# Bias of an embedding by a matmul, and two new orders of work in the attention stages of a one-core language-model tower

**Profile.** How to read it: one execution, slowest core, us unless ns; L and a number is a source line. 1 busy time by engine, 2 the same in 40 slices (tenths; PEclk the granted TensorE clock), 3 DMA queues, 4 the chain that set the end, 5 groups by cost and what they waited for, 6 DMA issues and landing times.

```text
span 1855.9 us, 30118 instructions
## 1 busy us (share of the span) xinstructions
PE 1596.6 (86%) x10087; PEld 850.8 (46%) x10149; DVE 1295.9 (70%) x2170; ACT 886.8 (48%) x1870; POOL 711.3 (38%) x1026
## 2 busy tenths in 40 slices
PE   5888979879897998979988888988989889898985
PEld 3344444445444444444444444444444444544542
DVE  5678676676766767667775768757677586767754
ACT  3254544445444454444554445454454545445453
POOL 3336162452515435053351625425153261624322
PEclk9899999999998999989999999999999999999987
DMA  7435152441515335152441524424163341524010
GB/s 260 121 91 142 37 154 72 132 114 60 151 47 149 97 94 142 39 148 86 112 133 53 137 69 131 114 87 131 40 163 88 111 125 39 154 74 114 13 35 23
DMA packets 145233, 189.39 MB, mean 102 GB/s; under 512 B 11904, under 2 KB 104384, under 8 KB 145088
## 3 DMA queue, kind: packets, MB, share of 16 engines
q1 hardware_dynamic: 129672, 137.04, 25.9%
q0 software_dynamic: 15360, 50.34, 9.9%
q10 hardware_dynamic: 56, 0.00, 0.0%
HBM read 123.25 MB, written 64.09 MB: 101 GB/s over the span
## 4 chain that ended last, share of the span: by engine, by line
DVE 36%; PE 25%; ACT 17%; issue 15%; DMA 4%; POOL 1%; DVEq 0%; SPq 0%; ACTq 0%; POOLq 0%
DVE catB L1056 6%; DVE catT L1061 5%; DVE xn L1158 3%; DVE bst L1071 3%; ACT dec L916 3%; DVE hbuf L1078 2%; PE mma L261 2%; PE mmc L261 2%; PE mma L262 2%; PE mma L263 2%; PE mmc L263 2%; PE mmc L262 2%; PE mmb L261 2%; DVE amax L1161 2%; DVE hbuf L1148 2%
## 5 line engine op out<-in xcount | busy, mean ns | idle before, releaser
L1061 DVE SCALAR_TENSOR_TENSOR catT<-catB,catT 128x512 f16<-128x512 f32 x180 | 171.1, 950 | 106.1 <-ACT catT L867 106.1
L458 POOL TENSOR_SCALAR_AFFINE_SELECT dec<-dec 128x512 f32<-128x512 f32 x64 | 44.2, 691 | 513.2 <-ACT dec L916 512.6
L1056 DVE STREAM_TRANSPOSE catB<-catq 128x512 f32<-128x512 f32 x180 | 196.9, 1094 | 0.6 <-DMA catq<-cat_scr 0.6
L261 PE MATMUL mmb<-wo,oT 128*128 128x512 f16 x196 | 93.1, 475 | 114.4 <-DVE oT L1143 114.4
L261 PE MATMUL mma<-wt,catT 128*128 128x512 f16 x384 | 150.7, 393 | 5.3 <-DVE catT L1052 2.1
L262 PE MATMUL mma<-wt,catT 128*128 128x512 f16 x384 | 150.1, 391 | 0.0
L263 PE MATMUL mma<-wt,catT 128*128 128x512 f16 x384 | 149.5, 389 | 0.0
L261 PE MATMUL mmc<-wt,catT 128*128 128x512 f16 x384 | 146.3, 381 | 2.1 <-DVE catT L1052 2.1
L867 ACT ACTIVATE catT<-catB 128x512 f16<-128x512 f32 x180 | 111.5, 620 | 74.5 <-DVE catB L1056 74.5
L263 PE MATMUL mmc<-wt,catT 128*128 128x512 f16 x384 | 146.2, 381 | 0.0
L262 PE MATMUL mmc<-wt,catT 128*128 128x512 f16 x384 | 146.2, 381 | 0.0
(11 more groups left out here) (325 smaller groups left out, 4841.1 us busy)
## 6 DMA issues: line engine op xcount, KB each, us to landing
cat_scr<-cat SPq DMA_DIRECT2D x60, 768.0 KB, 3.2
catq<-cat_scr SPq DMA_DIRECT2D x240, 192.0 KB
cumb<-cum_scr SPq DMA_DIRECT2D x64, 256.0 KB, 3.8
out_dram<-obuf SPq DMA_DIRECT2D x64, 256.0 KB, 2.0
k32T<-in_L_tok_W_dram SPq DMA_DIRECT2D x8, 256.0 KB, 6.5
cat<-n_L_tok_ngram_table_dram,idx_now POOLq DMA_INDIRECT x128, 3.6
vs<-in_L_tok_W_dram SPq DMA_DIRECT2D x4, 256.0 KB, 8.1
cat<-L_tok_unigram_table_dram,idx_now POOLq DMA_INDIRECT x64, 4.6
```

The lines of the kernel that those rows point to most:

```text
L261: nc.tensor.matmul(mm, act_hi, w_hi_, start=first, stop=False)
L1056: V.transpose(catB_slot(c, g).rearrange("p (q m i) -> p m q i", q=KD, m=4), catq[:, c % 2, :, g, :].rearrange("p m (j q) -> p m q j", q=KD ...
L1061: V.scalar_tensor_tensor(catT[:, g, 1, :], catB_slot(c, g), SW, catT[:, g, 0, :], ALU.mult, ALU.subtract).then_inc(cat_lo[g], 1)
```

**Timings so far.**

| what | value |
|---|---|
| median time of three runs | 1852.82 us |
| time of the profiled execution | 1857.61 us |
| span of its profile | 1855.9 us |
| TensorE busy | 1596.6 us, 86% of the span |
| VectorE busy | 1295.9 us, 70% |
| ScalarE busy | 886.8 us, 48% |
| GpSimd busy | 711.3 us, 38% |
| one projection stage, 863.3 to 902.5 us | 39.2 us; TensorE 37.03, VectorE 26.28 busy; clock 1.00 |
| the attention stage after it, 902.5 to 970.7 us | 68.2 us; TensorE 59.60, VectorE 52.65, ScalarE 34.46, GpSimd 41.92 busy; clock 0.95 |
| bias pass on VectorE (line 1066) | 64 of 0.68 us, 43.7 us |
| block transposes on VectorE (line 1056) | 180 of 1.09 us, 196.9 us |
| low halves of the embedding on VectorE (line 1061) | 180 of 0.95 us, 171.1 us |

**Reference program.**

```python
concat = [unigram_table[x], ngram_table[hash2(x)], ngram_table[hash3(x)]]     # 3 x 512
out = concat @ W + b                                                          # 1536 x 512
h = out * rsqrt(mean(out * out) + 1e-6) * norm_w

q, k, v = silu(ln(h) @ Wq), silu(ln(h) @ Wk), ln(h) @ Wv                      # 4 heads of 128
ld = log_sigmoid(ln(h) @ Wf)
o = decayed causal linear attention(q, k, v, ld)                              # with a running state
h = h + (o * rsqrt(mean(o * o) + 1e-6) * norm_w_attn) @ Wo

beta = max(|ln(h)|) / 127
h = h + (round(ln(h) / beta) @ ternary(weight).T) * alpha * beta
```

**Change tried.** The bias becomes one more matmul at the end of a tile's embedding sum: a 64-row block holds the high half of the scaled bias in row 0, its low half in row 32 and zeros elsewhere, and is multiplied by a 64 x 128 block of the scale. The pass that added the bias (`tok_out`) goes, and with it its semaphore; the mean square and the norm read the PSUM bank, and the bank's next writer waits for the norm. In `a_phase` VectorE makes the low half of the attention output, and the masked scores, ahead of the block transpose of the third slice, and the norm of the previous tile ahead of the third slice's low half. The last attention stage gets a list of its own on TensorE, ScalarE, VectorE and GpSimd (`tail`), in which a tile's attention comes ahead of the output projection of the tile before.

```diff
 # TensorE, tok_matmul
-                                  k == 0, k == NG * KD - 1)
+                                  k == 0, False)
+                if g == NG - 1:
+                    last = nc.tensor.matmul(tok_bank(c)[:, :], sw_rows[:, :], bias_r[:, :], start=False, stop=True)
 # TensorE, q_phase; a_phase in the same way
-                    pe.wait_ge(h0_ok, tiles(b, c0 + 2))
+                    pe.wait_ge(h_ok, tiles(b, c0 + 2))
 # TensorE, the last attention stage
+            def tail(b, c0):
...
+                for t in range(TM):
+                    c = c0 + t
+                    attend(b, c, False)
+                    if c + 1 < TS - 1:
+                        k_transpose(b, c + 1)
+                    if t >= 1:
+                        if t >= 2:
+                            pe.wait_ge(h2_ok, tiles(b, c - 2))
+                        out_proj(b, c - 1, mmb)
+                    if t < 2:
+                        pe.wait_ge(o32_ok, tiles(b, c))
+                        scores(b, c + 2, False)
+                    on_transpose(b, c)
...
 # ScalarE
             def mean_square(b, c):
-                act.wait_ge(h0_ok, tiles(b, c))
-                copy(junk[:, :], hbuf[:, c % TS, :], ACT.Square, accum_out=ms[:, c % 2:c % 2 + 1]).then_inc(ms_ok, 1)
+                act.wait_ge(tok_mm[NG - 1], tiles(b, c))
+                copy(junk[:, :], tok_bank(c)[:, :], ACT.Square, scale=SW ** -2, accum_out=ms[:, c % 2:c % 2 + 1]).then_inc(ms_ok, 1)
 # VectorE
-            def tok_out(b, c):
-                dve.wait_ge(tok_mm[NG - 1], tiles(b, c))
-                V.scalar_tensor_tensor(hbuf[:, c % TS, :], tok_bank(c)[:, :], SW ** -2, bias_b[:, :], ALU.mult, ALU.add).then_inc(h0_ok, 1)
-
             def tok_norm(b, c):
                 dve.wait_ge(rms_ok, tiles(b, c))
-                V.scalar_tensor_tensor(hbuf[:, c % TS, :], hbuf[:, c % TS, :], rms_r[:, c % 2:c % 2 + 1], normt_b[:, :],
+                V.scalar_tensor_tensor(hbuf[:, c % TS, :], tok_bank(c)[:, :], rms_r[:, c % 2:c % 2 + 1], normt_b[:, :],
 # VectorE, a_phase
                     if nxt and t >= 1:
                         cat_split(b, n, 1)
-                        cat_transpose(b, n, 2)
                     if t >= 1:
                         oT_split(b, c - 1)
                     dve.wait_ge(sc_mm, tiles(b, c))
                     dve.wait_ge(dec_ok, tiles(b, c))
                     V.scalar_tensor_tensor(p32[:, :], score_bank(c, nxt)[:, :], SP / SQ ** 2, dec[:, :, :].rearrange("p h i -> p (h i)"),
                                            ALU.mult, ALU.mult).then_inc(p32_ok, 1)
-                    if nxt:
+                    if nxt and t >= 1:
+                        cat_transpose(b, n, 2)
+                    if nxt and t == 0:
+                        cat_split(b, n, 2)
+                    if nxt and t >= 1:
+                        tok_norm(b, n - 1)
+                    if nxt and t >= 1:
                         cat_split(b, n, 2)
                     if nxt and t < TM - 1:
                         cat_transpose(b, n + 1, 0)
-                    if nxt and t >= 1:
-                        tok_norm(b, n - 1)
                     if t >= 1:
                         attn_residual(b, c - 1, mmb)
...
-                    if nxt:
-                        tok_out(b, n)
```

More of the change, by code:

```diff
@@ L66, in lm_tower_kernel @@
         wffn = sb("wffn", [P, KD, D], bf16)
-        bias_b = sb("bias_b", [P, D])
+        bias_hi = sb("bias_hi", [64, D], f16)
+        bias_r = sb("bias_r", [64, D], f16)
+        sw_rows = sb("sw_rows", [64, P], f16)
         normt_b = sb("normt_b", [P, D])
@@ L134, in lm_tower_kernel @@
         obuf = sb("obuf", [P, 2, D])
+        bias_b = xn2
         wabs = sb("wabs", [P, 1]); alpha = sb("alpha", [P, 1]); ainv = sb("ainv", [P, 1])
@@ L155, in lm_tower_kernel @@
         wf_hi, wf_lo, wabs_ok, wabs_mm, alpha_step, fq_step, fq_tr = map(sem, "wf_hi wf_lo wabs_ok wabs_mm alpha_step fq_step fq_tr".split())
-        fq_ok, sp_gate, h0_ok, ms_ok, rms_u_ok, rms_ok, h_ok = map(sem, "fq_ok sp_gate h0_ok ms_ok rms_u_ok rms_ok h_ok".split())
+        fq_ok, sp_gate, ms_ok, rms_u_ok, rms_ok, h_ok = map(sem, "fq_ok sp_gate ms_ok rms_u_ok rms_ok h_ok".split())
         bst_ok, mv_ok, ln_u_ok, ln_ok, xn_ok, xn_tr, xnT_hi = map(sem, "bst_ok mv_ok ln_u_ok ln_ok xn_ok xn_tr xnT_hi".split())
@@ L177, in lm_tower_kernel @@
         first_copied = sem("first_copied")
+        bias_hi_ok, bias_ok = sem("bias_hi_ok"), sem("bias_ok")
         round_ok, wo_in, wo_hi, wo_lo = map(sem, "round_ok wo_in wo_hi wo_lo".split())
@@ L394, in _ @@
             pool.memset(one_c[:, :], 1.0).then_inc(const_set, 1)
+            pool.memset(bias_r[:, :], 0.0).then_inc(const_set, 1)
+            pool.memset(sw_rows[:, :], SW).then_inc(const_set, 1)
             pool.memset(magic_c[:, :], MAGIC).then_inc(const_set, 1)
             pool.memset(nmagic_c[:, :], -MAGIC).then_inc(const_set, 1)
-            pool.wait_ge(const_set, 9)
+            pool.wait_ge(const_set, 11)
             for m, op, mul, step in ((ident, ALU.not_equal, 1, -1), (ident16, ALU.not_equal, 1, -1), (upto, ALU.is_ge, -1, 1)):
@@ L437, in rms @@
                 i = slice(c % 2, c % 2 + 1)
-                inv_sqrt(b, c, ms[:, i], ms_ok, rms_u[:, i], rms_u_ok, rms_r[:, i], rms_ok, ALU.mult, 1.0 / D, ALU.add, RMS_EPS)
+                up = SW ** 4
+                inv_sqrt(b, c, ms[:, i], ms_ok, rms_u[:, i], rms_u_ok, rms_r[:, i], rms_ok, ALU.mult, up / D, ALU.add, up * RMS_EPS)
             def layer(b, c):
@@ L503, in a_phase, with masked_lo, state_decay @@
                     attn_rms(b, c)
+            def masked_lo(b, c):
+                pool.wait_ge(p_hi, tiles(b, c))
+                pool.tensor_tensor(pT[:, 1, :], p32[:, :], pT[:, 0, :], ALU.subtract).then_inc(p_lo, 1)
+            def state_decay(b, c):
+                t = c % TM
+                pool.wait_ge(st32_ok, states(b, c))
+                pool.tensor_tensor(stdec[:, :, :], st32[:, :, :], ex[:, 1, t, :].unsqueeze(2).to_broadcast([P, H, P]),
+                                   ALU.mult).then_inc(stdec_ok, 1)
+            def tail(b, c0):
+                state_decay(b, c0)
+                masked_lo(b, c0)
+                decay_mask(b, c0 + 1)
+                for t in range(TM):
+                    c = c0 + t
+                    if c < TS - 1:
+                        pool.wait_ge(st_hi, states(b, c + 1))
+                        pool.tensor_tensor(st[:, 1, :], st32[:, :, :].rearrange("p h f -> p (h f)"), st[:, 0, :],
+                                           ALU.subtract).then_inc(st_lo, 1)
+                    if c + 1 < TS - 1:
+                        kd_split(b, c + 1)
+                    if t < TM - 1:
+                        masked_lo(b, c + 1)
+                    if c + 1 < TS - 1:
+                        state_decay(b, c + 1)
+                    if t < TM - 2:
+                        decay_mask(b, c + 2)
+                    attn_rms(b, c)
+                    if t >= 1:
+                        layer2(b, c - 1)
             pool.wait_ge(idx_ok, 1)
@@ L530, in _ @@
             q_phase(NB - 1, TM, True)
-            a_phase(NB - 1, TM, False, False)
+            tail(NB - 1, TM)
             layer2(NB - 1, TS - 1)
@@ L690, in q_phase @@
                     ffn(b, p2, trb)
-                pe.wait_ge(h0_ok, tiles(b, c0 + 3))
+                pe.wait_ge(h_ok, tiles(b, c0 + 3))
                 v_proj(b, c0 + 3)
@@ L772, in a_phase @@
                         if t >= 2:
-                            pe.wait_ge(h0_ok, tiles(b, n - 2))
+                            pe.wait_ge(h_ok, tiles(b, n - 2))
                         tok_matmul(b, n, 0)
@@ L795, in a_phase, with tail @@
                         tok_matmul(b, n, 2)
+            def tail(b, c0):
+                qk_free(b, c0, 4)
+                pe.wait_ge(qk_hi, blocks(b, c0, 2 * H - 1))
+                pe.wait_ge(qk_lo, blocks(b, c0, 2 * H - 1))
+                scores(b, c0, False)
+                qk_free(b, c0, 7)
+                scores(b, c0 + 1, False)
+                for t in range(TM):
+                    c = c0 + t
+                    attend(b, c, False)
+                    if c + 1 < TS - 1:
+                        k_transpose(b, c + 1)
+                    if t >= 1:
+                        if t >= 2:
[5 more added lines that the diff above has]
+                    on_transpose(b, c)
+                    if t >= 2:
+                        yq_transpose(b, c - 2)
+                        if t == 3:
+                            pe.wait_ge(out_ok, tiles(b, c - 3))
+                        ffn(b, c - 2, mma)
             pe.wait_ge(const_ok, 3)
@@ L813, in _ @@
                     if g == 0 and c >= 2:
-                        pe.wait_ge(h0_ok, c - 1)
+                        pe.wait_ge(h_ok, c - 1)
+                    if c == 0 and g == NG - 1:
+                        pe.wait_ge(bias_ok, 2)
                     tok_matmul(0, c, g)
@@ L836, in _ @@
```

(75 more changed lines are left out.)

**Estimate beforehand.** It took the attention stages as bound by one chain of engines taking turns, none full. About 4.2 us for each of 15 stages, 63 us, plus 8 us for the last stage made 71 us: 1782 us, 1745 to 1822 for 8 in 10.

**Effect.** Run time went down by 5.9%.

| what | before | after |
|---|---|---|
| median time | 1852.8 us (1852.13 to 1853.5, 4 runs) | 1743.84 us (1740.46 to 1745.49, 4 runs) |
| ratio, 95% interval | | 0.941 (0.9393 to 0.9426) |
| span of the profile | 1855.9 us | 1743.7 us |
| TensorE busy | 1596.6 us, 86% | 1580.4 us, 91% |
| VectorE busy | 1295.9 us, 70% | 1222.5 us, 70% |

The kernel became 109 us faster, 5.9%. TensorE has 64 matmuls more to do and is yet busy for 16 us less, while more of its matmuls run at the higher of its two clock levels (2.4 and 1.2 GHz); its idle time fell from 259.3 to 163.3 us (span less busy).

A forecast was written before the change was run, and what follows sets the result against it.

The forecast's parts named there:

- the new order: VectorE's list in attention stages beside the next tiles' embedding: reordering transpose, low half and norm saves about 1 + 4 us a stage.
- the bias matmul: TensorE, end of a tile's embedding sum: one added 512-column matmul, 0.22 us a tile, charged 0.8 us a stage.
- the last stage: Last attention stage, 66 us: the next tile's attention no longer waits behind the previous tile's projection; given 8 us.
- A further microsecond or so a stage, from the third step: Work behind VectorE's filled idle time comes about 2 us sooner in two steps, about half that in the third.
- start: Start of the program, before the attention stages: about even.
- The hole of 2.4 us: VectorE idles 2.38 us before the third slice's low part; transpose and norm fill it, about 2 us sooner in two steps.
- the swap of transpose and low half: Stage's second step: 1.07 us transpose goes behind the low half, projection starts about 1 us sooner; little in the next step.
- VectorE's collisions with GpSimd: Strongest opposing case: waits only move, SBUF passes collide again, bias matmul paid in full; about 1866 us, slower given 0.08.
- the pass that goes away: Bias pass on VectorE, 0.68 us a tile, removed; said to stand mostly ahead of waits.

**Why the prediction was wrong.**

It forecast 1782 us, 1745 to 1822: the right way, and 38 us too slow. Its sum was 63 us from 15 attention stages, made of 5 us a stage for the new order less 0.8 us a stage for the bias matmul, and 8 us for the last stage. A further microsecond or so a stage, from the third step, it named and did not add. By the traces (spans of 1855.9 and 1743.7 us, so 112.2 us) the terms came out thus:

| term | forecast | measured | by |
|---|---|---|---|
| VectorE's new order, 15 stages | 75 | 82.1 | the order alone, on the kernel before |
| bias matmul for bias pass, 15 stages | -12 | +20.4 | after against the order alone |
| last attention stage | 8 | 12.3 | the two traces |
| start | 0 | -2.6 | the two traces |
| sum | 71 | 112.2 | |

**The main cause of the result is VectorE's new order, above all the place of the norm.** The new order alone, on the kernel before, took 82.1 us off the stages. With the previous tile's norm alone put back behind the third slice's low half, the changed kernel took 1823.08 us for 1743.84: 79 us of the 109. VectorE runs its list in order, and the chain of each step goes once through that list, from the masked scores over the attention's residual and the quantisation to ScalarE's rounding and the next low half. The hole of 2.4 us in which VectorE waited for ScalarE's high half was in that chain. With the norm put back, 51.6 of the 85.9 us that the stages lost in the trace are a quantisation that starts later in the second and third steps, mostly because the hole is open again; 18.9 are its first pass, which becomes longer.

**The new order: the size was nearly right, partly by luck, as one half of its mechanism was missing.** The prediction held that the transpose and the norm fill the hole, that all behind comes 2 us sooner in two steps of a stage and half that in the third, and that the swap of transpose and low half gives a microsecond in the second step alone. With the order alone the four distances of a stage became 0.9, 1.8, 1.7 and 1.1 us shorter, close to its 1, 2, 2 and the 1 that it did not add. With the swap undone alone, the changed kernel took 1754.18 us, with 0.8 us more in that first distance and none in the second and third: right too.

But of the 1.8 and 1.7 us only 1.1 each are an earlier start of the quantisation; 0.7 and 0.5 are the quantisation's first pass, which took 0.86 and 0.78 us on the mean for 1.60 and 1.29 before. The prediction had no such term: it named VectorE's collisions with GpSimd only as the way in which the change could fail. The shorter pass hangs on the norm's result being early. GpSimd takes the tile's layer norm ahead of its passes over state and keys. With the hole filled by the next tile's transpose and the norm behind (1800.5 us), GpSimd stood idle 2.5 us for the norm's statistics in one step read in its trace, and ran those passes later, against VectorE's quantisation, which took 1.67 us for 0.88. In that kernel half of what the open hole had cost in the second and third steps came back, 25.5 of 51.6 us, and next to nothing of the 18.9 us of the longer pass. The transpose did not close the hole in full, and the last step of a stage had none to fill it. That the collision is what makes the pass longer is read from the traces; no run takes it away by itself.

**The step that failed is the bias term: its sign was wrong.** The prediction said that the pass that goes away stands mostly ahead of waits, which holds for the new order (with the order alone, the pass kept, there is a wait of 1.42 us behind it, and after the whole change one of 1.99), and then charged the matmul as the only effect. It overlooked a line of the diff: the norm now reads the PSUM bank and not the tile in SBUF. In the new order the norm falls beside GpSimd's pass over the scores. Read from SBUF it took 1.50 us there, read from PSUM 0.72, on the mean of 45 tiles each; beside no such pass it took 0.75 us either way, so where the operand lies makes no difference by itself. The step's difference, 0.70 us in the step read, is of that size. No run changes only where the norm reads from; that this is what the bias part brought rests on these rows. So the bias part, forecast as 12 us lost, brought 20.4: this miss of 32 us is most of the 41 between the two sums. (Made alone, in VectorE's old order, the same exchange brought 14.4 us.) The matmul's price was misread as well, 0.41 us and not 0.22, as it has another form than its neighbours. But with the matmul doubled the stages grew by 6.4 us of 13.2 added, and not at all between the second, third and fourth tiles, where VectorE's list sets the pace.

**Two small terms.** The last stage gave 12.3 us for 8: the kernels with the old list took 65.6 to 66.2 us from its first masked scores to the end of the profile, and after took 53.3. TensorE's waits of 11.9 us ahead of the projection there are gone, and one of 5.0 us for the attention output of the stage's third tile is new. The start became 2.6 us longer and was forecast even.

**The clock was not in the sum, and where most of the gain lies nothing is missing by it.** Before, 216 of the 588 projection matmuls counted ran at the low clock level, 0.43 us from start to start, 206 of them behind a wait of TensorE of over 1.5 us; after, 40 of 588, the rest 0.22 us. In one step read in both traces, 20.3 and 17.8 us long, TensorE was busy for 16.4 and 15.1 us. But the faster matmuls did not make the step shorter. Before, the distance from the second tile's masked scores to the third's was 20.31 to 20.33 us in the five stages with seven or eight matmuls at the low level, and 20.32 to 20.34 in eight of the ten with none (the first and the last stage, both with none, were 20.98 and 19.18). After, the distance from the third to the fourth was 16.90 or 16.91 us in six stages, four of them with eight matmuls at the low level and two with none. The chain goes over VectorE there, and TensorE waits for it either way. Over the projection stage the low level can cost something: with the norm put back, every second one of those distances, all but the last, was 57.14 to 57.33 us with such matmuls and 56.95 without. So in the steps that gave most, the low clock was a trace of the waits and no second gain.

VectorE's and GpSimd's passes holding each other is described in the Trainium skill, "SBUF — State Buffer", section "Who interferes with whom": an instruction of VectorE with two SBUF inputs contends with one of GpSimd that reads SBUF, as they share a port, while one with at most one SBUF input outside the two-port modes does not. The trace agrees: the norm with two inputs from SBUF takes 1.50 us beside GpSimd's pass, with one from PSUM 0.71. The same section counts `tensor_scalar` among those that can take the two-port modes, when their operands meet the conditions, and so contend; the quantisation's first pass is a `tensor_scalar`, and the trace agrees there too, with 0.55 us on the mean for the 26 of before that overlap no large GpSimd pass and 1.53 for the 38 that do.

**What to carry to other kernels.**

In a kernel whose engines run fixed lists, look for the hole in the list that the chain goes through, and fill it with work that is long enough, at best with work whose result another engine waits for: a transpose in the norm's place, shorter and not there in every step, gave about a third of what the norm gave, and next to nothing of what the norm's early result spares VectorE. When a change moves an operand from SBUF to PSUM, price the pass that reads it anew, with what GpSimd does at that moment. Matmuls at the low clock are no sure sign of lost time: where another engine's list sets the pace, a step can take the same time with them and without.

**What the runs showed of the hardware.**

- VectorE's quantisation pass, 0.55 us alone, is not slowed a little when it meets a GpSimd pass over SBUF, but held to its end: it ended 0.29 us behind GpSimd's second pass in two runs, whether it had begun 0.59 us (after) or 1.38 us (the transpose in the norm's place) before that pass ended. In each of the eight traces, all such passes of over 0.6 us that overlap a large GpSimd pass, 29 to 36 of them, ended 0.3 us behind it.
- The norm, with both tensors in SBUF, took 1.50 us beside a GpSimd pass and 0.75 beside none; with one tensor in PSUM it took 0.72 beside the same pass.
- A 64-row matmul of 512 columns between 128-row ones took 0.41 us of TensorE's list; a second one behind it 0.22 us.
- A wait of like length was followed by the low clock in one place and not in another: before, 2.49 us ahead of a projection with 8 of its 12 matmuls at 0.63 us; after, 2.51 us with none. It is so within one kernel too: in after, waits of 2.06 to 2.08 us were followed by eight such matmuls in some stages and by none in others.
